# Two top-2 experts per token, chosen later: moving the choice of a group's experts from the group before into its own shared part

## The chip, the cores and the metric

The kernel runs on one core of a Trainium2 chip. The metric is the device time of one execution in microseconds (us), the median of several. Five engines work side by side, each through its own list of instructions in order: TensorE (PE, matrix products), VectorE (DVE), ScalarE (ACT), GpSimd (POOL) and SyncE (SP, which issues most transfers). An instruction waits for semaphores that other engines raise; whatever stands behind it on its engine waits with it.

## What is computed

The input x is 32 sequences of 128 steps with 128 features. Four residual layers follow each other. Cut to what matters:

```python
# 1 gated recurrence over the steps, as a product of retentions
f, i = sigmoid(x @ Wf.T + bf), sigmoid(x @ Wi.T + bi)
fn, inn = f / (f + i + eps), i / (f + i + eps)
x1 = x + recurrence(fn, inn * (x @ Wh.T + bh), cond)
# 2 two shared experts and the best 2 of 8 routed experts
s = sigmoid(concat(x1, cond) @ W_router.T)
idx = top_k(s + router_bias, 2)
gates = s[idx] / sum(s[idx])
shared = sum(silu(x1 @ w1[e].T) * (x1 @ w3[e].T) @ w2[e].T for e in 2) / 2
routed = sum(gates[e] * (gelu(x1 @ r1[e].T) @ r2[e].T) for e in 8)
x2 = x1 + (shared + routed) / 4
# 3 a linear layer whose matrix has a low-rank part of its own for each sequence, 4 a masked gain
x3 = x2 + gelu(x2 @ W_eff[b].T + bias)
out = x3 + mask * x3
```

## The kernel before

The data lies feature by step: a group is 4 sequences, a tile of 128 features x 512 steps, and there are 8 groups, 0 to 7. All eight routed experts are computed for every step and weighted by a gate that is zero for those not chosen. The order on each engine is written out by hand; nothing is scheduled by a program. The work of one group g is spread over these pieces (lines of the kernel before in brackets):

- **The chain.** PE multiplies x by the three gate matrices two groups ahead (`gates_pre`, L934); ACT takes the two sigmoids (`sigmoids`, L281: `forget`, `inp`); POOL adds them (`gate_total`, L470); ACT takes log and exp for the inverse of that sum (`inverses`, L300); DVE makes `inp_cand` (`candidates`, L569); POOL makes `new_info` (L446); DVE makes `forget_norm` and `rate` (`normalize`, L490), then two scans (`suffix_product` L496, `decay_product` L502); POOL `scaled` (L451) and `x_decay` (L458); DVE a third scan (`scaled_sum`, L559) and the tile x1 (`residual1`, L564). x1 is split into a rounded high part on ACT and the rest on POOL (`split_x1`, L331 and L465), since the products with x1 run as three passes over halves of the numbers (`split_product`, L910).
- **The choice.** PE multiplies x1 by the router (`route`, L1023), ACT takes the sigmoid (`scores`, L322), and DVE does a transpose, 23 steps on at most 128x32 numbers, and a transpose (`turn_scores` L576 to `gates_out` L650). Each small step waits for the one before. SP writes the gates to memory and reads them back spread over all 128 partitions, in four transfers of two experts each (`spread_gates`, L226).
- **The shared part.** Four pairs of products (`shared_up`, L990), ACT's silu (L335), DVE's product `h_shared` (`shared`, L656), and four products down into the sum bank (`shared_down`, L1014).
- **The experts.** Eight times: product up (`up`, L1032), ACT's gelu (L350), DVE's product with the gate (`expert`, L662: `h_gated`), product down into the same sum bank (`expert_down`, L1051). Expert e + 5 goes up behind the down product of expert e, since only five banks are free.
- **The rest.** `residual2` (L680) adds the sum bank to x1, `lowrank` (L951) and `effective` (L687) make the matrix of layer 3, `linear` (L1057) applies it, `residual3` (L697) and ACT's `output` (L369) finish the group.

PE goes through `step(g)` (L1067): `shared_up(g, 1)`, `linear(g - 1)`, `shared_up(g, 2)` and `(g, 3)`, `shared_down(g, 0)` and `(g, 1)`, `gates_pre(g + 2)`, `route(g + 1)`, the other two `shared_down`, five `up`, then the eight `expert_down` with the other three `up` between them. The first pair of the next group, `lowrank(g + 1)` and `shared_up(g + 1, 0)`, stands ahead of down product 6.

DVE alternates `start(g)` (L831), which holds the shared part and the chain of group g + 1, and `experts(g)` (L851), which holds the eight gated products and, between them, the choice of group g + 1. So the gates of a group are ready a whole group ahead, except for groups 0 and 1: group 0 has its choice in `first_step` (L776), and group 1 has it in `second_start` (L808) among its own shared part and the chain of group 2. SP's order is `store(g - 2)`, `load_lowrank(g + 1)`, `spread_gates(g)`.

`forget` is one buffer: the sigmoid of group g + 2 waits until `normalize` of group g + 1 has read it (L283).

## Time and profile before

| what | value |
|---|---|
| median of 3 runs | 233.6 us (233.37 to 234.06) |
| the profiled execution | 235.71 us, of which 233.9 us are the span from the first to the last instruction |
| PE / DVE / ACT / POOL busy | 95% / 78% / 64% / 20% of the span |
| PE's granted clock | 0.99 of full speed over the span |
| chain that ended last | PE 58%, DVE 24%, DMA 8%, issue 5%, ACT 3% |
| table loads on ACT | 34 of 1.28 us |
| transfers of gates | 32 of 512 KB |

The first column of a timeline row is the start in us from the beginning of the span, the second the time until the piece ended. A note in square brackets tells how long the engine was idle before the piece, and who released it. L669 and the like are lines of the kernel. Matmul rows overlap, since products are pipelined; how long a product holds PE is read from the distance of two starts. Below, su(g,0) is the first pair of group g, `shared_up(g, 0)`, and down(g,0) its first `expert_down`.

### The profile page before, as it was taken

How to read it: one execution, taken by the hardware profiler on the slowest of the kernel's cores; microseconds unless marked ns; L12 is line 12 of the kernel's file. 1: busy time of each engine (PE TensorE's matmuls, PEld its weight loads, DVE VectorE, ACT ScalarE, POOL GpSimd, SP SyncE). 2: the span in 40 equal slices, each digit the busy share in tenths (PEclk: the TensorE clock that was granted, in tenths of full speed). 3: DMA queues.
4: the chain of work that ended last, by engine and by line, in shares of the span. 5: the costliest groups of instructions: out<-in, count | busy, mean ns of one | idle time of the engine just before them, and what ended most of it. 6: DMA issues, size and time to landing. Idle time of an engine off the chain costs nothing.

```text
span 233.9 us, 2882 instructions
## 1 busy us (share of the span) xinstructions
PE 223.3 (95%) x862; PEld 137.7 (59%) x862; DVE 182.0 (78%) x432; ACT 149.6 (64%) x257; POOL 45.9 (20%) x41
## 2 busy tenths in 40 slices
PE   8799999987989899999999999999999999999994
PEld 8476455454454576647565766557665756476752
DVE  2894989999789995989588976989597966932544
ACT  2975976832797448684886568675878468425741
POOL 0001042632300323024400442024401330000000
PEclk9979999999999999999999999999999999999999
DMA  6970073000280039001560029002650049002801
GB/s 184 352 265 0 10 247 142 1 0 0 71 302 1 0 90 322 34 0 50 147 251 0 1 84 335 24 3 64 167 214 0 0 125 319 1 0 100 322 37 52
DMA packets 10129, 25.25 MB, mean 108 GB/s; under 512 B 1408, under 2 KB 3456, under 8 KB 9984
## 3 DMA queue, kind: packets, MB, share of 16 engines
q1 hardware_dynamic: 9680, 24.78, 31.4%
q10 hardware_dynamic: 432, 0.27, 0.4%
q8 instruction: 7, 0.11, 0.2%
q14 instruction: 10, 0.08, 0.1%
HBM read 22.42 MB, written 2.62 MB: 107 GB/s over the span
## 4 chain that ended last, share of the span: by engine, by line
PE 58%; DVE 24%; DMA 8%; issue 5%; ACT 3%; SPq 1%; DVEq 0%; ACTq 0%
PE bank L1054 15%; PE bank L1021 8%; PE bank L912 7%; PE bank L913 7%; PE bank L914 7%; DVE h_gated L669 5%; DMA gates<-gate_dram 4%; DMA gate_dram<-gate_T 2%; DVE h_shared L659 2%; DMA small<-in_small 2%; PE two_banks L1063 2%; DVE forget_norm L492 2%; PE two_banks L962 1%; PE bank L918 1%; ACT L271 1%
## 5 line engine op out<-in xcount | busy, mean ns | idle before, releaser
L1054 PE MATMUL bank<-h_gated,w_down 128*128 128x512 f32 x128 | 62.8, 599 | 2.0 <-DVE h_gated L669 1.7
L912 PE MATMUL bank<-x_hi,w_hi 128*128 128x512 f32 x105 | 57.9, 551 | 0.6 <-DVE h_shared L659 0.6
L352 ACT ACTIVATE bank<-bank 128x512 f32<-128x512 f32 x56 | 32.7, 593 | 22.5 <-PE bank L914 21.8
L669 DVE TENSOR_TENSOR h_gated<-bank,gates 128x512 f32<-128x512 f32 x56 | 37.3, 682 | 10.2 <-DMA gates<-gate_dram 6.2
L271 ACT ACT_TABLE_LOAD x34 | 43.6, 1283 | 1.3 <-PEq L1182 0.7
L913 PE MATMUL bank<-x_hi,w_lo 128*128 128x512 f32 x105 | 41.7, 397 | 0.0
L914 PE MATMUL bank<-x_lo,w_hi 128*128 128x512 f32 x105 | 41.4, 395 | 0.0
L1054 PEld LDWEIGHTS bank<-h_gated,w_down 128*128 128x128 f32 x128 | 23.4, 189 | 19.7 <-issue 9.1
L341 ACT ACTIVATE silu<-bank 128x512 f32<-128x512 f32 x24 | 14.2, 597 | 28.7 <-PE bank L914 25.7
L1021 PE MATMUL bank<-h_shared,w_down 128*128 128x512 f32 x64 | 30.8, 604 | 0.6 <-DVE h_shared L659 0.6
L912 PEld LDWEIGHTS bank<-x_hi,w_hi 128*128 128x128 f32 x105 | 19.8, 189 | 15.4 <-issue 11.2
L913 PEld LDWEIGHTS bank<-x_hi,w_lo 128*128 128x128 f32 x105 | 19.8, 189 | 11.9 <-issue 9.3
L659 DVE SCALAR_TENSOR_TENSOR h_shared<-silu,bank 128x512 f32<-128x512 f32 x32 | 21.5, 672 | 3.2 <-ACT silu L341 3.1
L449 POOL TENSOR_TENSOR new_info<-inp_cand,inv_sum 128x512 f32<-128x512 f32 x7 | 9.8, 1395 | 68.9 <-ACT inv_sum L306 68.9
L914 PEld LDWEIGHTS bank<-x_lo,w_hi 128*128 128x128 f32 x105 | 19.7, 188 | 4.7
L1021 PEld LDWEIGHTS bank<-h_shared,w_down 128*128 128x128 f32 x64 | 11.6, 189 | 11.9 <-issue 9.4
L573 DVE SCALAR_TENSOR_TENSOR inp_cand<-bank,small,inp 128x512 f32<-128x512 f32 x7 | 5.2, 746 | 12.4 <-PE bank L948 8.2
L474 POOL TENSOR_TENSOR gate_sum<-forget,inp 128x512 f32<-128x512 f32 x7 | 9.9, 1415 | 22.6 <-DVE x L557 16.0
L467 POOL TENSOR_TENSOR x_lo<-x,x_hi 128x512 fp32r<-128x512 f32 x7 | 9.0, 1287 | 21.9 <-ACT x_hi L333 21.9
L561 DVE TENSOR_TENSOR_SCAN scaled_cum<-scan_mask,scaled 128x516 f32<-128x516 f32 x7 | 12.4, 1772 | 0.0
L455 POOL TENSOR_TENSOR scaled<-suffix,new_info 128x512 f32<-128x512 f32 x7 | 8.3, 1192 | 18.8 <-DVE suffix L499 18.8
L462 POOL TENSOR_TENSOR x_decay<-decay,x_all 128x512 f32<-128x512 f32 x7 | 8.3, 1190 | 13.3 <-DVE decay L506 13.3
(147 smaller groups left out, 316.7 us busy)
## 6 DMA issues: line engine op xcount, KB each, us to landing
gates<-gate_dram SPq DMA_DIRECT2D x32, 512.0 KB, 5.5
out_T<-out_sb SPq DMA_DIRECT2D x7, 256.0 KB, 2.0
x_all<-in_xT SPq DMA_DIRECT2D x1, 1280.0 KB, 9.7
u_in<-in_uD SPq DMA_DIRECT2D x8, 128.0 KB, 3.3
x_all<-in_xT SPq DMA_DIRECT2D x3, 256.0 KB, 4.7
w_raw<-in_r1T SPq DMA_DIRECT2D x1, 512.0 KB, 6.0
w_down<-in_r2T SPq DMA_DIRECT2D x1, 512.0 KB, 7.6
gate_dram<-gate_T SPq DMA_DIRECT2D x8, 64.0 KB
```

The costliest lines, as they stand in the source:

```text
L271: nc.scalar.preload_act_table_set(name)
L341: nc.scalar.activation(silu[s % 2][:], PAIRS[s][0][:], ACT.Silu).then_inc(silu_ready, 1)
L352: nc.scalar.activation(UP[e][:], UP[e][:], ACT.Gelu).then_inc(gelu_ready, 1)
L474: nc.gpsimd.tensor_tensor(gate_sum[:], forget[:], inp[:], ALU.add).then_inc(gate_sum_ready, 1)
L561: nc.vector.tensor_tensor_scan(scaled_cum[:], scan_mask[:], scaled[:], 0.0, ALU.mult, ALU.add)\
L659: nc.vector.scalar_tensor_tensor(h_shared[:, s, :], silu[s % 2][:], 1.0 / SHARED, PAIRS[s][1][:], ALU.mult, ALU.mult).then_inc(h_shared_re ...
L669: tt(h_gated[k % NH][:], UP[e][:], gates[g % 2][:, e * N:(e + 1) * N], ALU.mult).then_inc(h_gated_ready, 1)
L912: nc.tensor.matmul(out, w_hi[:, w, :], hi, start=True, stop=False)
L913: nc.tensor.matmul(out, w_lo[:, w, :], hi, start=False, stop=False)
L914: return nc.tensor.matmul(out, w_hi[:, w, :], lo, start=False, stop=True)
L1021: nc.tensor.matmul(ACC[:], w_down[:, s, :], h_shared[:, s, :], start=(s == 0), stop=False)
L1054: nc.tensor.matmul(ACC[:], w_down[:, SU + e, :], h_gated[k % NH][:], start=False, stop=(e == E - 1))\
```

## The change

It moves four things and adds one buffer:

1. **DVE.** `second_start` is gone. In groups 1 to 7, `start(g)` now holds the group's own choice, among `effective`, `residual2` and the `h_shared` products, and behind it `normalize` and `suffix_product` of group g + 1. `experts(g)` begins with `candidates(g + 2)`, `decay_product` and `scaled_sum` of group g + 1, then gated product 0, `residual1(g + 1)`, and the other gated products. In group 0, `scaled_sum`, `residual1` and the split of the shared weights (`shared_low`) each stand one gated product later.
2. **PE.** From group 1 on, `lowrank`, `shared_up(g + 1, 0)` and then `route(g + 1)` stand ahead of down product 3, where the first two stood ahead of 6 and the route behind `gates_pre`.
3. **ACT.** From group 1 on, the high part of x1(g + 1) is taken behind gelu 4 instead of behind the silus, and the score sigmoid behind the eighth gelu, under a table load of its own.
4. **POOL.** `gate_total(g + 2)` stands ahead of `split_x1(g + 1)`.
5. **Two buffers for `forget`**, one for even and one for odd groups; the wait on `normalize` is now for the group two before.

```diff
-        forget = sb("forget", [128, N])
+        forget = [sb(f"forget{p}", [128, N]) for p in range(2)]
...
             def sigmoids(g):
                 act.wait_ge(gates_mm, 3 * g + 1)
-                act.wait_ge(forget_norm_ready, g)
+                if g >= 2:
+                    act.wait_ge(forget_norm_ready, g - 1)
...
                 if g == 0:
                     load_table("natural_log_exp_and_others")
                     inverses(1)
-                elif nxt:
-                    split_x1(g + 1)
-                if nxt:
+                if g + 2 < GROUPS:
                     load_table("sigmoid_and_others")
-                    if g + 2 < GROUPS:
-                        sigmoids(g + 2)
-                    if g >= 1:
-                        scores(g + 1)
+                    sigmoids(g + 2)
                 load_table("gelu_and_others")
...
+                    if e == 4 and g >= 1 and nxt:
+                        split_x1(g + 1)
...
                 if g == 0:
                     split_x1(1)
+                if nxt:
                     load_table("sigmoid_and_others")
-                    scores(1)
+                    scores(g + 1)
...
                 add_x(g + 1)
-                split_x1(g + 1)
                 if g + 2 < GROUPS:
                     gate_total(g + 2)
+                split_x1(g + 1)
...
                 expert(0, 2)
+                expert(0, 3)
                 scaled_sum(1)
-                expert(0, 3)
+                expert(0, 4)
                 residual1(1)
-                expert(0, 4)
                 expert(0, 5)
                 expert(0, 6)
+                expert(0, 7)
                 shared_low()
-                expert(0, 7)
...
             def start(g):
...
+                turn_scores(g)
+                top_first(g)
+                one_first(g)
                 effective(g)
+                top_second(g)
+                residual2(g - 1)
+                shared(g, 0)
+                one_second(g)
+                chosen_sum(g)
+                shared(g, 1)
+                chosen_inverse(g)
+                chosen_gates(g)
+                gates_out(g)
                 if nxt:
                     normalize(g + 1)
...
                 if nxt:
-                    turn_scores(g + 1)
-                    top_first(g + 1)
-                    one_first(g + 1)
+                    decay_product(g + 1)
+                    scaled_sum(g + 1)
                 expert(g, 0)
                 if nxt:
-                    top_second(g + 1)
+                    residual1(g + 1)
...
-                if g >= 1 and nxt:
-                    route(g + 1)
                 shared_down(g, 2)
...
-                    if e == 6 and nxt:
+                    if e == (3 if g >= 1 else 6) and nxt:
                         lowrank(g + 1)
                         shared_up(g + 1, 0)
+                        if g >= 1:
+                            route(g + 1)
                     expert_down(g, e)
```

On DVE, around the point where the gates leave (`gate_T`), before: the last gated products of group 1 and the start of group 2. The gates here are those of group 2.

```order
L648 TENSOR_TENSOR gate_cols<-gate_a,even 128x4x8
L669 TENSOR_TENSOR h_gated<-bank,gates 128x512
L654 STREAM_TRANSPOSE gate_T<-gate_cols 128x128
L669 TENSOR_TENSOR h_gated<-bank,gates 128x512 x2
L674 TENSOR_TENSOR w_gate_lo<-w_gate,w_gate_hi 128x384
L678 TENSOR_TENSOR x_lo<-x_all,x_hi 128x512
L693 SCALAR_TENSOR_TENSOR w_eff<-two_banks,w_lin 128x512
L492 TENSOR_TENSOR forget_norm<-forget,inv_sum 128x512
L494 TENSOR_SCALAR rate<-forget_norm 128x4x128
L499 SCALAR_TENSOR_TENSOR suffix<-rate,pad_one 128x516
L684 SCALAR_TENSOR_TENSOR x<-bank,x_1 128x512
L659 SCALAR_TENSOR_TENSOR h_shared<-silu,bank 128x512
```

And with the change, in the same group: the end of the choice of group 2, in its own shared part, up to its first gated product.

```order
L647 TENSOR_TENSOR gate_cols<-gate_a,even 128x4x8
L653 STREAM_TRANSPOSE gate_T<-gate_cols 128x128
L491 TENSOR_TENSOR forget_norm<-forget,inv_sum 128x512
L493 TENSOR_SCALAR rate<-forget_norm 128x4x128
L658 SCALAR_TENSOR_TENSOR h_shared<-silu,bank 128x512
L498 SCALAR_TENSOR_TENSOR suffix<-rate,pad_one 128x516
L658 SCALAR_TENSOR_TENSOR h_shared<-silu,bank 128x512
L572 SCALAR_TENSOR_TENSOR inp_cand<-bank,small,inp 128x512
L502 COPY carry<-small 128x4
L505 SCALAR_TENSOR_TENSOR decay<-rate,carry 128x516
L560 SCALAR_TENSOR_TENSOR scaled_cum<-scan_mask,scaled 128x516
L668 TENSOR_TENSOR h_gated<-bank,gates 128x512
```

The gates used to leave DVE two gated products before the end of the group before; now nine instructions stand between them and the first product that needs them, the last three of the chain of the next group.

On PE, at the end of group 1 before: the last `up` (three passes), three down products, `lowrank` and the first pair of group 2, and the last two down products.

```order
L912 MATMUL bank<-x_hi,w_hi 128x512
L913 MATMUL bank<-x_hi,w_lo 128x512
L914 MATMUL bank<-x_lo,w_hi 128x512
L1054 MATMUL bank<-h_gated,w_down 128x512 x3
L962 MATMUL two_banks<-u_in,v_in 128x256 x2
L912 MATMUL bank<-x_hi,w_hi 128x512
L913 MATMUL bank<-x_hi,w_lo 128x512
L914 MATMUL bank<-x_lo,w_hi 128x512
L912 MATMUL bank<-x_hi,w_hi 128x512
L913 MATMUL bank<-x_hi,w_lo 128x512
L914 MATMUL bank<-x_lo,w_hi 128x512
L1054 MATMUL bank<-h_gated,w_down 128x512 x2
```

With the change, the same stretch:

```order
L929 MATMUL two_banks<-u_in,v_in 128x256 x2
L879 MATMUL bank<-x_hi,w_hi 128x512
L880 MATMUL bank<-x_hi,w_lo 128x512
L881 MATMUL bank<-x_lo,w_hi 128x512
L879 MATMUL bank<-x_hi,w_hi 128x512
L880 MATMUL bank<-x_hi,w_lo 128x512
L881 MATMUL bank<-x_lo,w_hi 128x512
L995 MATMUL bank<-x_0,small 32x128 x4
L1021 MATMUL bank<-h_gated,w_down 128x512 x5
```

Three down products moved behind the first pair of the next group, and the route of the next group came in between.

On ACT, behind the gelus of group 1, before (the silus of group 2 follow):

```order
L352 ACTIVATE bank<-bank 128x512 x4
L271 ACT_TABLE_LOAD
L302 ACTIVATE log_sum<-gate_sum,eps_col 128x512
L306 ACTIVATE inv_sum<-log_sum 128x512
L271 ACT_TABLE_LOAD
```

and with the change:

```order
L334 ACTIVATE x_hi<-x_0 128x512
L353 ACTIVATE bank<-bank 128x512 x3
L271 ACT_TABLE_LOAD
L329 ACTIVATE score_rows<-bank,route_cond 128x128
L271 ACT_TABLE_LOAD
L303 ACTIVATE log_sum<-gate_sum,eps_col 128x512
L307 ACTIVATE inv_sum<-log_sum 128x512
L271 ACT_TABLE_LOAD
```

One more table load and the score sigmoid stand between the gelus and the log; it is so in groups 1 to 5, while in group 6 the load only moves. SP's list is the same in both kernels.

## Rows read from the trace of the kernel before

**Rows 1.** Busy time by stage, cut at su(g,0): stretch, length, PE, PEld, DVE, ACT, POOL, clock.

```profile
44.44:75.75 31.31, 27.97 (x101) 15.34 (x99) 27.83 (x77) 18.87 (x32) 6.86 (x7) 1.00 0.21 70
...
102.46:128.33 25.87, 25.87 (x103) 16.43 (x102) 21.56 (x49) 18.15 (x32) 6.24 (x5) 1.00 0.31 101
180.06:204.71 24.65, 24.33 (x95) 14.50 (x93) 20.14 (x47) 15.17 (x27) 4.95 (x4) 1.00 0.33 106
204.71:233.90 29.19, 25.76 (x96) 16.50 (x94) 12.37 (x25) 12.53 (x29) 0.00 (x0) 0.98 0.28 102
```

**Rows 2.** Chain that ended last, in order of time: start, us, what.

```profile
19.44 0.40 PE bank L1028 x8
...
48.22 0.70 DVE forget_norm L492
...
59.52 2.50 DMA gate_dram<-gate_T
62.03 4.32 DMA gates<-gate_dram
...
114.75 0.35 PE bank L1028 x8
...
125.19 2.57 PE bank L1054 x6
```

**Rows 3.** Timeline of PE: a down product of group 1, places in groups 3 and 6.

```profile
67.29 1.12 PE L1054 MATMUL bank<-h_gated,w_down 128*128 128x512 f32 x2 [1.06 <-DVE h_gated L669]
...
103.97 1.88 PE L1054 MATMUL bank<-h_gated,w_down 128*128 128x512 f32 x4
...
107.08 1.05 PE L1063 MATMUL two_banks<-x,w_eff 128*128 128x128 f32 x8
...
120.35 1.02 PE L1054 MATMUL bank<-h_gated,w_down 128*128 128x512 f32 x2
...
190.20 0.43 PE L1028 MATMUL bank<-x,small 128*32 128x128 f32 x8
```

**Rows 4.** Timeline of DVE in group 0: the choice with two h_shared products inside.

```profile
20.26 0.31 DVE L580 STREAM_TRANSPOSE score<-score_rows 128x128 f32<-128x128 f32 x1 [2.65 <-ACT score_rows L328]
...
22.63 0.69 DVE L659 SCALAR_TENSOR_TENSOR h_shared<-silu,bank 128x512 f32<-128x512 f32 x1
...
26.35 0.68 DVE L659 SCALAR_TENSOR_TENSOR h_shared<-silu,bank 128x512 f32<-128x512 f32 x1
```

**Rows 5.** Groups of instructions by line, DVE: count, busy us, mean ns, idle before.

```profile
L659 DVE SCALAR_TENSOR_TENSOR h_shared<-silu,bank 128x512 f32<-128x512 f32 x32 | 21.5, 672 | 3.2 <-ACT silu L341 3.1
...
L506 DVE TENSOR_TENSOR_SCAN decay<-rate,carry 128x516 f32<-128x516 f32 x7 | 8.6, 1232 | 0.2
```

**Rows 6.** Timeline of POOL at the end of group 0.

```profile
41.44 1.27 POOL L467 TENSOR_TENSOR x_lo<-x,x_hi 128x512 fp32r<-128x512 f32 x1 [3.02 <-ACT x_hi L333]
42.67 2.25 POOL L474 TENSOR_TENSOR gate_sum<-forget,inp 128x512 f32<-128x512 f32 x1
```

**Rows 7.** Timeline of DVE: the shared weights' split, and a scan in group 3.

```profile
42.41 1.38 DVE L761 TENSOR_TENSOR w_lo<-w_raw,w_hi 128x1024 fp32r<-128x1024 f32 x1
...
109.36 1.86 DVE L561 TENSOR_TENSOR_SCAN scaled_cum<-scan_mask,scaled 128x516 f32<-128x516 f32 x1
```

**Rows 8.** Timeline of ACT behind the gelus of group 3.

```profile
125.83 1.28 ACT L271 ACT_TABLE_LOAD   x1
127.13 0.72 ACT L302 ACTIVATE log_sum<-gate_sum,eps_col 128x512 f32<-128x512 f32 x1
127.88 0.63 ACT L306 ACTIVATE inv_sum<-log_sum 128x512 f32<-128x512 f32 x1
```

**Rows 9.** Timeline of SP in group 3: gates written, gates read back.

```profile
110.64 0.57 SPq L228 DMA_DIRECT2D gate_dram<-gate_T  x1
...
113.48 1.75 SPq L234 DMA_DIRECT2D gates<-gate_dram  x4
```

**Rows 10.** The tile of gates, whole span: from a transfer's issue to its landing.

```profile
DMA to landing us min/median/max: 3.8/5.5/7.8
```

More of the change, by code:

```diff
@@ L274, in first_sigmoids @@
                 act.wait_ge(part(h, half_gates, gates_mm), 1)
-                nc.scalar.activation(forget[:, side(h)], FIRST_GATES[h][0][:, 0:HALF], ACT.Sigmoid, bias=biases[:, 0:1])\
+                nc.scalar.activation(forget[0][:, side(h)], FIRST_GATES[h][0][:, 0:HALF], ACT.Sigmoid, bias=biases[:, 0:1])\
                     .then_inc(part(h, half_forget, forget_ready), 1)
@@ L282, in sigmoids @@
                 act.wait_ge(gates_mm, 3 * g + 1)
[L283 to L284 removed]
+                if g >= 2:
+                    act.wait_ge(forget_norm_ready, g - 1)
+                nc.scalar.activation(forget[g % 2][:], gate_banks(g)[0][:], ACT.Sigmoid, bias=biases[:, 0:1])\
                     .then_inc(forget_ready, 1)
@@ L510, in first_total @@
                 dve.wait_ge(part(h, half_inp, inp_ready), 1)
-                tt(gate_sum[:, side(h)], forget[:, side(h)], inp[:, side(h)], ALU.add)\
+                tt(gate_sum[:, side(h)], forget[0][:, side(h)], inp[:, side(h)], ALU.add)\
                     .then_inc(part(h, half_sum, gate_sum_ready), 1)
@@ L521, in first_normalize @@
                 dve.wait_ge(part(h, half_inv, inv_sum_ready), 1)
-                tt(forget_norm[:, side(h)], forget[:, side(h)], inv_sum[:, side(h)], ALU.mult)\
+                tt(forget_norm[:, side(h)], forget[0][:, side(h)], inv_sum[:, side(h)], ALU.mult)\
                     .then_inc(part(h, half_norm, forget_norm_ready), 1)
@@ L798, in first_step @@
                 expert(0, 2)
+                expert(0, 3)
                 scaled_sum(1)
-                expert(0, 3)
+                expert(0, 4)
                 residual1(1)
-                expert(0, 4)
                 expert(0, 5)
                 expert(0, 6)
+                expert(0, 7)
                 shared_low()
-                expert(0, 7)
-            def second_start():
-                turn_scores(1)
-                top_first(1)
-                one_first(1)
-                effective(1)
-                top_second(1)
-                normalize(2)
-                residual2(0)
-                suffix_product(2)
-                one_second(1)
-                shared(1, 0)
-                chosen_sum(1)
-                chosen_inverse(1)
-                decay_product(2)
-                shared(1, 1)
-                chosen_gates(1)
-                scaled_sum(2)
-                shared(1, 2)
-                gates_out(1)
-                residual1(2)
-                shared(1, 3)
-                mask_gain()
             def start(g):
@@ L834, in start @@
                     x_low(g + 2)
+                turn_scores(g)
+                top_first(g)
+                one_first(g)
                 effective(g)
+                top_second(g)
[7 more added lines that the diff above has]
+                gates_out(g)
                 if nxt:
                     normalize(g + 1)
-                    suffix_product(g + 1)
-                residual2(g - 1)
-                shared(g, 0)
-                if nxt:
-                    decay_product(g + 1)
-                shared(g, 1)
-                if nxt:
-                    scaled_sum(g + 1)
                 shared(g, 2)
                 if nxt:
-                    residual1(g + 1)
+                    suffix_product(g + 1)
                 shared(g, 3)
+                if g == 1:
+                    mask_gain()
             def experts(g):
```

25 lines of the change are left out of this document (5 added, 20 removed).

## The prediction

> **What bounds the kernel now.** I read the page first: PE is busy 95% of the span and stands for 58% of the chain that ended last, DVE for 24%, transfers for 8%. So I cut the span at su(g,0) and asked where the length of a group differs [rows 1]. Group 3, 102.46 to 128.33, takes 25.87 us and PE is busy for all of it, at full clock: that is PE's pace, and reordering can't shorten it. Group 1 takes 31.31 us with PE busy for 27.97, group 2 takes 26.71 (75.75 to 102.46), group 6 takes 24.65. So about 6 us can be had, nearly all of them in group 1. There the chain of waits runs through the gates: the choice leaves DVE at 59.5, the gates take 2.50 us into memory and 4.32 us back [rows 2], and PE's first expert product down starts at 67.29 behind a wait on DVE [rows 3]. Elsewhere I expect little.
>
> I count time within a group from su(g,0). In dense group 3 [rows 3], the two down products behind su(3,0) start at 103.97 (1.51), `linear` at 107.08 (4.62), the gate products end at 114.75 (12.29) [rows 2], down(3,0) starts at 120.35 (17.89).
>
> **The path that the change sets, in a group from 2 on.** PE does the same work, but route (0.35) and three more down products (2.57 [rows 2]) stand inside, 2.92 together: `linear` is due at 7.54, the gate products end at 15.2 (the route left its place behind them), and down(g,0) is due at 17.89 + 2.57 = 20.46. All gates of the group must now be made in that time.
> - Scores. In group 0 the transpose on DVE begins 0.82 after route's start [rows 2, 4]; here route starts at 1.51, so 2.33. The extra table load, 1.28 [rows 8], runs between the last gelu and the end of route, so I cost it at nothing; its cover is su(g,0), and without it scores would come up to 1.28 late.
> - Choice. From 20.26 to 26.35 in group 0 are 6.09 us, less two `h_shared` of 0.60 each (a product is issued every 0.60 though it lasts 0.67 [rows 5]): 4.9, of which 2.37 lie ahead of the first `h_shared` [rows 4]. So 2.33 + 2.37 + 0.6 (`effective`) = 5.3. Here POOL interferes: log load, log and exp, 2.68 [rows 8], follow the scores, so `new_info` runs from about 5.0 to 6.3, and small steps with two operands in memory stop. That POOL and DVE exclude each other shows in group 0 [rows 6, 7]: DVE's split of weights, issued at 42.41 while POOL ran until 42.71, ended at 43.79, and POOL's next sum, begun at 42.67, took 2.25 instead of 1.27. So 6.4, which is also when the five down products end; then `residual2`, two `h_shared` and the other 2.5 of the choice: the gates leave DVE at 11.1. x2 is there at 7.0, half a us ahead of `linear`.
> - Transfers. 2.84 from issue to read-back in group 3 [rows 9], 4.32 for the first pair [rows 2]: gates at 18.3.
> - DVE meanwhile: `normalize` 0.70 [rows 2] and 0.45 for the rate, `h_shared`, a scan (1.15 to the next issue of 1.23 [rows 5]), `h_shared`: 14.6. Then `candidates` waits for the gate products: 15.3 to 16.0. `decay_product` until 17.4, `scaled_sum` until 19.2 at the contended 1.86 [rows 7], gated product 0, as long as an `h_shared` [rows 5]: 19.8. Due 20.46, so 0.6 to spare, and the gates themselves 0.9 ahead of their use.
> - x1(g+1) follows at about 20.5, its high part on ACT behind gelu 4 (whose product up stands just ahead of down(g,0), so about 22), its low part on POOL some 2 us later with a run of 1.27 [rows 6], against su(g+1,0) at 25.87: about 2 us to spare. The second `forget` buffer removes a wait that ends ahead of a table load: free, as is the other order on POOL.
>
> So from group 2 on I expect PE's pace, 25.87, and take 0.1 us a group for waits that I don't see, between nothing and 1.3 (the scan held through two POOL instructions, below); I take the value near nothing because DVE got in after one in the nearest rows [rows 6, 7].
>
> **The sum**, against the profiled 233.9.
> - su(1,0): 44.44 before. It waits for DVE's split of weights, which before collided with POOL [rows 6, 7] and now has one gated product more ahead of it. Between 43.8 and 44.7 by how long POOL holds up the scan; 44.1, nearer the early end, since `gate_total` is out of the way of the split.
> - Group 1: the choice no longer shares DVE with the chain of group 2. By the same steps the gates leave 8.5 after su(1,0), at 52.6 instead of 59.5, land at 59.4, and the first gated product, behind the scans, ends at 62.0: down(1,0) at 62.1. PE alone would be there at 44.1 + 17.89 - 0.35 = 61.6. Before: 67.29.
> - su(2,0): from down to su in group 3 are 128.33 - 120.35 = 7.98, less the three down products: 62.1 + 5.4 = 67.5.
> - su(6,0): four groups of 25.97: 171.4.
> - su(7,0): group 6 has no gate products, so its route, which stood behind them, came at 190.20 - 180.06 = 10.14 instead of 12.29 [rows 3]: 2.15 less, 23.7. The down products of `h_shared` come earlier too, the last of them due at 12.29 + 0.35 + 0.86 + 2.57 - 2.15 = 13.9, and `h_shared` 3 is there at 14.6 to 14.7: 0.8 lost, 195.9.
> - End: 29.19 before [rows 1], plus 2.92 for what now stands behind su(7,0), plus 0.5, since without gate products down(7,0) is due at 20.46 - 2.15 = 18.3 and its gated product, behind gates that land 0.1 to 0.2 earlier there, ends at 18.8: 228.5.
>
> The gain is 5.4 us. The profiled execution, 235.71 with 1.8 us around its span, lies 2.1 above the median of 233.6; against the median the time is **228.2**.
>
> **A rule against the change.** A table load lasts 1.28 us and the next instruction starts 0.02 behind it [rows 8]; the sum uses that. The Trainium skill, "ScalarE: Activation LUTs", section "What ACT_TABLE_LOAD costs", adds a drain of some 1.38 us to each load, 2.66 in all for a switch; the trace shows no such drain. By that page the three switches would bring the gates some 3.3 us later, and the time would be some 242 us (an estimate).
>
> **Rivals.**
> - Small waits in every group: DVE has little slack between 2.3 and 19.8, and any of `residual2`, `h_shared`, `scaled_sum` may be 0.3 to 0.8 late for PE in groups 1 to 5. For it speaks that DVE is busy 21.56 of 25.87 [rows 1] and now in one piece. 5 x 0.5 more: **230.7**. Chance 0.19.
> - The scan waits out two POOL instructions: `gate_total` now stands right behind `x_decay`, both while `scaled_sum` wants the ports. If POOL keeps them, the gated product ends 1.85 later, at 21.65: 1.2 late in groups 2 to 5, 1.85 in group 1 which has no slack. That is 6.6 less the 0.4 taken above, **234.4**, no change or just slower. Against it: DVE got in between two [rows 6, 7]. The Trainium skill, "SBUF — State Buffer", section "Who interferes with whom", has it that of the two whoever issues first holds the shared ports for the whole instruction; the trace agrees (0.30 us of waiting on DVE, 1.1 on POOL). Chance 0.04, half on either side.
> - Gates too late, slower than before: each group from 2 on now waits for its own gates, with no group of lead. Transfers of gates took 3.8 to 7.8 us to land [rows 10]. Being 1.5 late costs groups 2 to 5 nothing (19.8 against 18.3), but groups 6 and 7 pay all of it; from x = 1.9 on, with 2x + 4(x - 1.5), the 5.4 are gone. At 3 us late: 6.0 + 6.0 + 1.1 in group 1 (61.3 against 59.4) = 13.1, **241.3**. For it: a first pair at the median of 5.5 would be 1.2 late. Against it: the queue order is the same, and the first pair is issued first. The same lateness would come from ACT, where three table loads now stand in series between gelus and silus, if each held it an us longer than its row; against that, nothing stands between load and next instruction [rows 8]. Transfers 0.08, loads 0.01; of the 0.09, 0.03 for about 1.9 late, no change.
> - My forecast keeps 0.68. That the gates don't come earlier in group 1 at all is excluded by the order of instructions; only how much is open, and the first rival holds that.
>
> **The numbers.** About 0.3% (0.7 us) is what a measurement of this kernel can tell from no change. Faster: 0.68 + 0.19 = 0.87; within 0.3%: 0.02 + 0.03 = 0.05; slower: 0.02 + 0.06 = 0.08. The range goes from 226.7 (228.2 less 0.3 for su(1,0) at 43.8, 0.4 for no waits, 0.8 for no late `h_shared` 3) to 231.5, which takes in most of the first rival and leaves out about 0.18.
>
> **What would show it.** Right: gates leave DVE near 52.6 in group 1 and 11.1 after each su(g,0) after that; down(1,0) near 62; groups 2 to 5 at 25.9 to 26.0 us with PE busy throughout; 39 table loads. Wrong: waits of PE on `h_gated` in groups 2 to 5 (whose releaser tells scan from transfer), groups above 26.5, or group 1 still waiting for transfers.

## The result, and the profile after

The change makes the kernel 1.4% faster: 230.71 us, the median of six executions (229.88 to 231.68), beside 233.49 for the kernel before on the same chip; the ratio is 0.9859, with a 95% interval of 0.9829 to 0.9889. The forecast was 228.2 with a range of 226.7 to 231.5, so direction and range held and 2.5 us of the expected gain did not come. The profiled execution took 231.68 us, its span 229.9, 4.0 less than before; the forecast had 228.5 for it.

| us from the start of the span | before | forecast | after |
|---|---|---|---|
| su(1,0) | 44.44 | 44.1 | 43.68 |
| gates of group 1 leave DVE (end of `gate_T`) | 59.5 | 52.6 | 52.17 |
| down(1,0) | 67.29 | 62.1 | 61.49 |
| su(2,0) | 75.75 | 67.5 | 67.33 |
| su(6,0) | 180.06 | 171.4 | 171.85 |
| su(7,0) | 204.71 | 195.9 | 196.84 |
| end of the span | 233.9 | 228.5 | 229.9 |

Busy time of the changed kernel by stage, cut at su(g,0) like [rows 1] (the stretch, its length, then the engines in the order of the first line):

```profile
core 0: us, PE busy (x) PEld busy (x) DVE busy (x) ACT busy (x) POOL busy (x), PEclk, DMA share, GB/s
43.68:67.33 23.65, 23.48 (x85) 14.54 (x85) 21.83 (x50) 16.22 (x27) 7.02 (x5) 1.00 0.28 92
67.33:93.45 26.12, 26.10 (x103) 16.36 (x102) 21.71 (x50) 19.45 (x33) 7.07 (x5) 1.00 0.31 100
...
171.85:196.84 24.99, 24.32 (x95) 14.53 (x93) 19.53 (x47) 16.36 (x29) 5.82 (x4) 1.00 0.30 104
196.84:229.90 33.06, 29.15 (x110) 17.62 (x108) 17.20 (x51) 15.52 (x33) 0.00 (x0) 0.99 0.26 90
```

Group 1 fell from 31.31 to 23.65; 2.92 of that is PE work that now stands behind su(2,0), so 4.74 are gained. su(1,0) gave 0.76, group 2 another 0.59 (26.71 to 26.12). Groups 3 to 5 lost 0.26 each against 25.87, group 6 lost 0.34, and the end, less the same 2.92, 0.95. Together: 6.09 - 2.07 = 4.0.

The timeline of DVE shows the transposes of groups 1 and 2 at whose ends the gates leave; that of ACT shows, behind su(2,0), the added table load and the score sigmoid:

```profile
51.86 0.31 DVE L653 STREAM_TRANSPOSE gate_T<-gate_cols 128x128 f32<-128x128 f32 x1
...
78.37 0.31 DVE L653 STREAM_TRANSPOSE gate_T<-gate_cols 128x128 f32<-128x128 f32 x1
```

```profile
67.40 1.28 ACT L271 ACT_TABLE_LOAD   x1
69.42 0.37 ACT L329 ACTIVATE score_rows<-bank,route_cond 128x128 f32<-128x128 f32 x1 [0.73 <-PE bank L995]
69.80 1.28 ACT L271 ACT_TABLE_LOAD   x1
```

`gate_T` begins 11.04 behind su(2,0), so the gates leave at 11.35 (forecast 11.1). The load ends 0.73 before the route does: it costs nothing.

The timeline of PE shows the down products on which the time turns: the first two of group 1, the first two of group 2 with the product behind each, then shared_down 3 of group 6, down(6,0) and down(7,0):

```profile
61.49 1.02 PE L1021 MATMUL bank<-h_gated,w_down 128*128 128x512 f32 x2
...
63.38 1.13 PE L1021 MATMUL bank<-h_gated,w_down 128*128 128x512 f32 x2 [0.17 <-DVE h_gated L668]
...
87.76 1.02 PE L1021 MATMUL bank<-h_gated,w_down 128*128 128x512 f32 x2
88.21 0.80 PE L879 MATMUL bank<-x_hi,w_hi 128*128 128x512 f32 x1
...
89.51 1.12 PE L1021 MATMUL bank<-h_gated,w_down 128*128 128x512 f32 x2
90.07 0.80 PE L879 MATMUL bank<-x_hi,w_hi 128*128 128x512 f32 x1
...
186.61 1.13 PE L988 MATMUL bank<-h_shared,w_down 128*128 128x512 f32 x2 [0.58 <-DVE h_shared L658]
...
191.33 1.13 PE L1021 MATMUL bank<-h_gated,w_down 128*128 128x512 f32 x2
...
215.84 1.12 PE L1021 MATMUL bank<-h_gated,w_down 128*128 128x512 f32 x2 [0.47 <-DVE h_gated L668]
```

Where [rows 3] have a wait of 1.06 ahead of down(1,0), there is none. But the second down product is late in groups 1 to 5: in group 2 it stands 1.75 behind down(2,0), where the kernel before has 1.56 or 1.57 in groups 2 to 5; and a product that starts late holds PE for 0.56 until the next one, where the others take 0.45. That is 0.18 + 0.10 = 0.28, all of the 0.26. In group 1 it stands 1.89 behind, which makes 0.33 + 0.10 = 0.43. Why it is late shows on DVE and POOL in group 2:

```profile
83.72 1.23 DVE L505 TENSOR_TENSOR_SCAN decay<-rate,carry 128x516 f32<-128x516 f32 x1
84.87 1.21 DVE L560 TENSOR_TENSOR_SCAN scaled_cum<-scan_mask,scaled 128x516 f32<-128x516 f32 x1
85.99 0.67 DVE L668 TENSOR_TENSOR h_gated<-bank,gates 128x512 f32<-128x512 f32 x1
87.16 1.69 DVE L566 TENSOR_TENSOR x<-scaled_cum,x_decay 128x512 f32<-128x512 f32 x1 [0.51 <-POOL x_decay L461]
88.78 1.27 DVE L668 TENSOR_TENSOR h_gated<-bank,gates 128x512 f32<-128x512 f32 x2
```

```profile
85.03 2.03 POOL L461 TENSOR_TENSOR x_decay<-decay,x_all 128x512 f32<-128x512 f32 x1 [2.30 <-DVE decay L505]
87.02 1.28 POOL L473 TENSOR_TENSOR gate_sum<-forget,inp 128x512 f32<-128x512 f32 x1
```

`scaled_sum` now stands directly behind `decay`, so it begins 0.16 ahead of POOL's `x_decay` and runs at 1.21, where [rows 7] had 1.86; it is `x_decay` that takes 2.03. `residual1` waits 0.51 for it, and by then `gate_total` has begun and holds it: 1.69 us for an instruction of 0.68. The second gated product waits behind `residual1`.

### The profile page after: what moved, and what is told of

Read it like the earlier page. It is cut to its first block, busy times and chain, and to the rows that moved or that the text cites. A ratio compares the mean times of both kernels' runs of the same rounds, so it can differ in the third digit from the quotient of the medians.

```text
span 229.9 us, 2874 instructions
## 1 busy us (share of the span) xinstructions
PE 222.1 (97%) x862; PEld 138.0 (60%) x862; DVE 178.8 (78%) x432; ACT 156.9 (68%) x262; POOL 50.7 (22%) x41
## 4 chain that ended last, share of the span: by engine, by line
PE 72%; DVE 13%; DMA 8%; issue 3%; ACT 3%; DVEq 0%
PE bank L1021 23%; PE bank L879 9%; PE bank L880 8%; PE bank L881 8%; PE bank L988 8%; DMA gates<-gate_dram 4%; DVE h_gated L668 3%; DVE h_shared L658 2%; DMA small<-in_small 2%; DMA gate_dram<-gate_T 2%; PE two_banks L1030 2%; PE two_banks L908 2%; PE two_banks L929 2%; PE bank L885 1%; PE bank L908 1%
## 5 line engine op out<-in xcount | busy, mean ns | idle before, releaser
L1021 PE MATMUL bank<-h_gated,w_down 128*128 128x512 f32 x128 | 61.9, 603 | 0.8 <-DVE h_gated L668 0.6
L668 DVE TENSOR_TENSOR h_gated<-bank,gates 128x512 f32<-128x512 f32 x56 | 36.1, 677 | 11.1 <-ACT bank L353 5.6
L988 PE MATMUL bank<-h_shared,w_down 128*128 128x512 f32 x64 | 30.0, 593 | 0.6 <-DVE h_shared L658 0.6
L879 PEld LDWEIGHTS bank<-x_hi,w_hi 128*128 128x128 f32 x105 | 19.8, 188 | 14.7 <-issue 9.2
L880 PEld LDWEIGHTS bank<-x_hi,w_lo 128*128 128x128 f32 x105 | 19.8, 189 | 12.0 <-issue 9.3
L461 POOL TENSOR_TENSOR x_decay<-decay,x_all 128x512 f32<-128x512 f32 x7 | 13.4, 1909 | 15.6 <-DVE decay L505 15.6
L566 DVE TENSOR_TENSOR x<-scaled_cum,x_decay 128x512 f32<-128x512 f32 x7 | 10.3, 1465 | 2.5 <-POOL x_decay L461 2.5
L683 DVE SCALAR_TENSOR_TENSOR x<-bank,x 128x512 f32<-128x512 f32 x7 | 4.8, 691 | 7.2 <-PE bank L1021 7.1
```

What stands on the lines that cost most here:

```text
L461: nc.gpsimd.tensor_tensor(seq(x_decay), seq(decay)[:, :, 1:PAD], seq(x_all[:, cols(g)]), ALU.add)\
L566: tt(seq(x1[g % 2]), seq(scaled_cum)[:, :, 1:PAD], seq(x_decay), ALU.add).then_inc(x1_ready, 1)
L668: tt(h_gated[k % NH][:], UP[e][:], gates[g % 2][:, e * N:(e + 1) * N], ALU.mult).then_inc(h_gated_ready, 1)
L879: nc.tensor.matmul(out, w_hi[:, w, :], hi, start=True, stop=False)
L880: nc.tensor.matmul(out, w_lo[:, w, :], hi, start=False, stop=False)
L988: nc.tensor.matmul(ACC[:], w_down[:, s, :], h_shared[:, s, :], start=(s == 0), stop=False)
```

## The experiments

My theory: the gain comes from group 1 alone, and what was lost again are three things, the late second gated product in groups 1 to 5, a late h_shared 3 in group 6, and late gates in groups 6 and 7. Rivals: the gates or their transfers are late in every group; PE's longer way around the moved pair costs it; the second buffer or the moves in groups 2 to 7 are what pays.

All runs, stretches from their profiles (groups 2 to 5 is the mean of the four; the last column takes the end of the span to a tenth and is good to 0.05). The ratio is to the kernel before, run beside each on the same chip; kernels that ran on different chips are best compared by it.

| kernel | median us | ratio to before (95%) | su(1,0) | group 1 | groups 2 to 5 | group 6 | su(7,0) to end |
|---|---|---|---|---|---|---|---|
| changed | 230.71 | 0.9859 (0.9829 to 0.9889) | 43.68 | 23.65 | 26.13 | 24.99 | 33.06 |
| changed, again | 230.32 | 0.9863 (0.9828 to 0.9898) | 42.16 | 23.67 | 26.13 | 24.63 | 32.51 |
| residual1 later | 228.41 | 0.9777 (0.9748 to 0.9806) | 42.22 | 23.24 | 25.84 | 25.06 | 32.73 |
| gate_total back | 228.45 | 0.9790 (0.9758 to 0.9823) | 41.19 | 23.79 | 25.84 | 24.96 | 33.20 |
| decay first | 228.73 | 0.9772 (0.9747 to 0.9797) | 42.18 | 23.23 | 25.84 | 25.20 | 32.64 |
| group 1 undone | 233.93 | 1.0016 (0.9992 to 1.0040) | 42.76 | 27.92 | 26.13 | 24.63 | 32.76 |
| one forget buffer | 230.51 | 0.9855 (0.9827 to 0.9884) | 42.65 | 23.66 | 26.13 | 24.69 | 32.56 |
| gates later | 230.68 | 0.9859 (0.9816 to 0.9903) | 41.65 | 23.54 | 26.13 | 25.11 | 32.56 |
| h_shared 3 first | 228.84 | 0.9782 (0.9751 to 0.9813) | 42.09 | 23.25 | 25.84 | 25.09 | 33.01 |
| gates sooner | 227.05 | 0.9727 (0.9691 to 0.9764) | 41.29 | 23.22 | 25.84 | 24.64 | 32.30 |
| both of these | 227.57 | 0.9726 (0.9695 to 0.9757) | 41.73 | 23.22 | 25.84 | 25.27 | 32.33 |
| low-rank load first | 226.90 | 0.9694 (0.9667 to 0.9720) | 41.49 | 23.23 | 25.84 | 24.36 | 32.27 |

### The changed kernel again

> The changed kernel once more, beside the others on one chip. 230.7 us by its median so far (229.9 to 231.7), 0.986 of the kernel before. If the spread between single executions comes from the start of the program, the spans differ by what the stretch up to su(1,0) lasts and by nothing behind it: the granted clock of 10 to 15 us (0.66 in the two profiles so far) is then near 1 in a profile whose span is about 228, and su(1,0) comes 1 to 1.5 us earlier than 43.68. If it comes from transfers, su(1,0) stays and groups 6 and 7 differ.

The windows from 10 to 15 us, first in the first profile of the changed kernel, then in this one (the clock is the third number from the right):

```profile
10.00:15.00 5.00, 4.81 (x11) 2.31 (x12) 4.60 (x13) 4.43 (x12) 0.00 (x0) 0.66 1.06 336
```

```profile
10.00:15.00 5.00, 4.87 (x26) 3.46 (x27) 4.62 (x12) 4.43 (x11) 0.00 (x0) 1.00 1.05 349
```

At 0.66 PE does 11 products in these 5 us, at 1.00 it does 26. su(1,0) came 1.52 earlier, groups 1 to 5 are the same within 0.02, group 6 is 0.36 and group 7 some 0.5 shorter. So both expectations hold in part: single executions differ by the clock near the start and by how the gates land in groups 6 and 7, and 2.4 us between two spans (229.9 and 227.5) say nothing of a change. Stretches by group do, since groups 2 to 5 repeat to 0.02.

### residual1 one gated product later

```diff
                 expert(g, 0)
+                expert(g, 1)
                 if nxt:
                     residual1(g + 1)
-                expert(g, 1)
                 expert(g, 2)
```

> residual1(g + 1) behind gated product 1 instead of ahead of it, in groups 1 to 6. Theory (ports): in groups 1 to 5 residual1 waits 0.51 us for x_decay and is then held by gate_total (1.69 instead of 0.68), so gated product 1 is late, and down(g,1) comes 0.18 late and 0.10 more go in the restart, 0.28 a group. Then down(g,1) stands 1.57 behind down(g,0) instead of 1.75, groups 2 to 5 take 25.85 to 25.9 instead of 26.13, residual1 falls to a mean of about 0.7, and the time falls by 1.1 to 1.4 us, to 229.3 to 229.6. Rival (gates): the loss of 0.26 a group comes from gates or transfers that land late, and nothing changes: 230.5 to 230.9. Rival (order of PE): the longer way of PE around the moved pair and route costs it, groups stay at 26.1.

228.41, 1.9 below the changed kernel on the same chip, and the two intervals do not touch. Groups 2 to 5 take 25.84, the second down product stands 1.56 behind the first, group 1 takes 0.43 less: 0.43 + 4 x 0.295 = 1.6 us. That is more than the 1.1 to 1.4 that I expected, since group 1 paid 0.43 and not 0.28; what is left of the 1.9, 0.3 us, is no more than single executions differ by. Another expectation missed: `residual1` is as long as before.

```profile
84.12 1.26 DVE L668 TENSOR_TENSOR h_gated<-bank,gates 128x512 f32<-128x512 f32 x2
85.30 1.68 DVE L566 TENSOR_TENSOR x<-scaled_cum,x_decay 128x512 f32<-128x512 f32 x1
```

It is still held by `gate_total`, but now nothing that PE wants soon stands behind it. So it was its place that cost, and both rivals fall: the gates, and PE's way around the moved pair, are unchanged here.

### gate_total back behind split_x1

```diff
-                if g + 2 < GROUPS:
-                    gate_total(g + 2)
                 split_x1(g + 1)
+                if g + 2 < GROUPS:
+                    gate_total(g + 2)
```

> Only part 4 of the change undone: gate_total(g + 2) again behind the low part of x1(g + 1) on POOL. Theory (ports): residual1 still waits 0.5 us for x_decay but is not held by gate_total, 0.68 us long, so gated product 1 ends 1.0 earlier and is on time: groups 2 to 5 at 25.85 to 25.95, time 1.0 to 1.4 us less, 229.3 to 229.7. gate_total then runs about 25 us behind su(g,0), and the log of group g + 2 waits for it for some tenths at most, which the silus hide. Rival (gates): no change. Rival (part 4 was needed): the log load and the silus behind it come late, shared products wait, and the time rises by over 0.5 us.

228.45, below the 229.3 to 229.7 that I expected, groups 2 to 5 at 25.84 again: the same loss removed from POOL's side. DVE in group 2:

```profile
84.82 0.69 DVE L566 TENSOR_TENSOR x<-scaled_cum,x_decay 128x512 f32<-128x512 f32 x1 [0.51 <-POOL x_decay L461]
85.43 1.28 DVE L668 TENSOR_TENSOR h_gated<-bank,gates 128x512 f32<-128x512 f32 x2
```

`residual1` still waits its 0.51 for `x_decay`, and then takes 0.69. So part 4 of the change, which I had costed at nothing, cost some 1.2 us in groups 2 to 5. In group 1 the old place is not free either: the group takes 23.79, 0.55 more than with residual1 later. `gate_sum` runs there from 39.96 for 2.27 and holds a small step of the choice, which takes 0.94 instead of 0.19:

```profile
41.34 0.94 DVE L612 TENSOR_TENSOR biased<-score,small 128x32 f32<-128x32 f32 x1
```

The log of group 2 waits 0.64 for `gate_sum` as well.

### decay ahead of candidates

```diff
-                if g + 2 < GROUPS:
-                    candidates(g + 2)
                 if nxt:
                     decay_product(g + 1)
+                if g + 2 < GROUPS:
+                    candidates(g + 2)
+                if nxt:
                     scaled_sum(g + 1)
```

> From the changed kernel, decay_product(g + 1) ahead of candidates(g + 2) in groups 1 to 5, so that the next scan no longer stands right behind decay and POOL's x_decay is issued first. Theory (of the two, whoever issues first runs at its own length and the other is held): x_decay falls from 2.03 to 1.2 us, scaled_sum rises from 1.21 to 1.7 to 1.9, both in groups 2 to 5; residual1 finds x_decay done, and gate_total, issued while the scan runs, is held instead and ends before it matters or holds residual1 less: down(g,1) comes 1.56 behind down(g,0), groups 2 to 5 take 25.85, time 1.0 to 1.6 less than the changed kernel, 228.8 to 229.6. Rival (DVE's scan always goes first, whatever the order): scaled_sum stays at 1.2 and x_decay at 2.0.

228.73, just under the expected range, groups 2 to 5 at 25.84. DVE and POOL in group 2:

```profile
82.66 1.80 DVE L560 TENSOR_TENSOR_SCAN scaled_cum<-scan_mask,scaled 128x516 f32<-128x516 f32 x1
84.38 0.66 DVE L668 TENSOR_TENSOR h_gated<-bank,gates 128x512 f32<-128x512 f32 x1
84.96 1.13 DVE L566 TENSOR_TENSOR x<-scaled_cum,x_decay 128x512 f32<-128x512 f32 x1
```

```profile
82.18 1.19 POOL L461 TENSOR_TENSOR x_decay<-decay,x_all 128x512 f32<-128x512 f32 x1 [1.37 <-DVE decay L505]
83.33 2.21 POOL L473 TENSOR_TENSOR gate_sum<-forget,inp 128x512 f32<-128x512 f32 x1
```

With 0.48 of a lead for `x_decay` the lengths change sides: the scan 1.80 instead of 1.21, `x_decay` 1.19 instead of 2.03, and `gate_sum`, issued while the scan was waiting, 2.21 instead of 1.28. In both orders whoever issues first runs at its own length; the rival that the scan always goes first falls.

### The order of group 1 undone

DVE's `second_start` of the kernel before is put back for group 1 alone, and the chain of group 2 is left out of `experts(1)`:

```diff
...
             first_step()
-            for g in range(1, GROUPS):
+            second_start()
+            experts(1)
+            for g in range(2, GROUPS):
```

> DVE's order of group 1 as before (choice of group 1 among the h_shared products and the whole chain of group 2, then the gated products alone); all else as changed. Theory: the whole gain comes from group 1, whose gates now leave DVE at 51.9 instead of 59.5. With them leaving at about 58.7 (59.5 less the 0.76 by which su(1,0) is earlier), down(1,0) comes at 66.5 instead of 61.49, and the time rises by 4.8 to 5.1 us, to 235.3 to 235.8, above the kernel before: what the other groups got costs 1.5 to 2 us. Rival: half or more of the gain comes from the moves in groups 2 to 7 (the pair ahead of down product 3, the gates made in their own group); then the time rises by 1 to 2.5 us only, to 231.7 to 233.2.

233.93, no different from the kernel before (1.0016, 0.9992 to 1.0040). Groups 1 and 2:

```profile
42.76:70.68 27.92, 24.57 (x84) 14.29 (x85) 22.29 (x50) 16.31 (x27) 6.18 (x5) 1.00 0.23 78
70.68:96.81 26.13, 26.11 (x104) 16.37 (x102) 21.69 (x50) 19.45 (x33) 7.08 (x5) 1.00 0.28 100
```

```profile
57.49 0.30 DVE L653 STREAM_TRANSPOSE gate_T<-gate_cols 128x128 f32<-128x128 f32 x1
```

```profile
65.17 1.12 PE L1046 MATMUL bank<-h_gated,w_down 128*128 128x512 f32 x2 [1.21 <-DVE h_gated L668]
```

`gate_T` begins 14.73 behind su(1,0) instead of 8.18, and group 1 takes 4.27 more (27.92 against 23.65); everything behind it keeps its length. The 4.27 are three terms: down(1,0) comes 22.41 behind su(1,0) instead of 17.81, 4.60 more; it now starts late itself, 0.10 more; and the second down product is no longer late, 0.43 less, which I had left out. The median rose by 3.6, less than the 4.8 to 5.1 I expected; the 0.7 between the median and the stretch is not accounted for. The rival falls: without group 1, all the other moves together bring nothing, nor do they cost the 1.5 to 2 us that I expected. That the order of group 1 alone, put into the kernel before, would bring the whole gain is not shown; no run tried it.

### One forget buffer

```diff
-        forget = [sb(f"forget{p}", [128, N]) for p in range(2)]
+        forget = [sb("forget", [128, N])] * 2
...
-                if g >= 2:
-                    act.wait_ge(forget_norm_ready, g - 1)
+                act.wait_ge(forget_norm_ready, g)
```

> From the changed kernel, part 5 undone: one buffer for forget, whose sigmoid waits for normalize of the group before. Theory (as predicted, the buffer is free): from group 1 on normalize(g + 1) ends 12.2 behind su(g,0) and ACT comes to the sigmoid at 13 or later, no wait; in group 0 the sigmoid of group 2 waits for normalize(1) and the gelus start up to 0.6 later. Time within 0.7 us of the changed kernel (230.3 to 230.7). Rival (the buffer is a main part of the gain): the gelus of group 0 or of every group start late, the time rises by over 1.5 us.

230.51 and the same stretches from su(1,0) on. In group 0 the sigmoid does wait, 1.33, and PE waits 0.39 for the first gated product; with su(1,0) at 42.65, inside the 41.19 to 42.76 of the runs at full clock, no cost can be told. The buffer is free, as forecast.

### Gates later

```diff
-                gates_out(g)
                 if nxt:
                     normalize(g + 1)
+                gates_out(g)
```

> From the changed kernel, gates_out behind normalize(g + 1): the gates of groups 1 to 6 leave 1.15 us later (0.70 and 0.45 by DVE's rows), those of group 7, where nothing is normalized, as before. Theory (gates have slack only in groups 2 to 5): su(3,0), (4,0) and (5,0) stay 26.1 us or less apart, since PE does not need gated product 0 until 20.43 behind su(g,0) and has it at 19.3; a gated product 0 that starts up to 1.0 later still makes it, and residual1 behind it may even find gate_total done. Groups 1 and 6 pay, 0.5 and 1.1 us. Time +0.5 to +1.6, 230.9 to 232.0. Rival (the gates bound every group): each of groups 1 to 6 pays 1.15, the time rises by 6 to 7 us, to 236 to 238.

No change by the median, where I expected 0.5 to 1.6 us more. Groups 2 to 5 keep 26.13, so a delay of 1.15 is free there, as the prediction's rival on late gates said. DVE in group 2:

```profile
84.97 0.69 DVE L668 TENSOR_TENSOR h_gated<-bank,gates 128x512 f32<-128x512 f32 x1 [1.02 <-ACT bank L353]
85.57 1.15 DVE L566 TENSOR_TENSOR x<-scaled_cum,x_decay 128x512 f32<-128x512 f32 x1
```

The first gated product now waits 1.02 (the gelu named had long been done; it is the gates), and `residual1` behind it is held for only 1.15. What hides the delay is the second down product, late in any case: down(2,0) itself starts 0.09 later here, and the second one is as late as before. Group 1 paid nothing, where I expected 0.5, and group 6, at 25.11, is 0.12 or 0.48 above the two profiles of the changed kernel, where I expected 1.1.

### h_shared 3 first, gates sooner, and both

All three stand on the kernel with `residual1` later. The first moves the scan `suffix_product` of group 6 behind h_shared 3. The second changes SP's order and cuts the first read-back in two:

```diff
             for g in range(2, GROUPS):
+                spread_gates(g)
                 store(g - 2)
                 if g + 1 < GROUPS:
                     load_lowrank(g + 1)
-                spread_gates(g)
...
-                for q in range(E // 2):
+                for e in range(2):
+                    one = gate_dram[g, e:e + 1].rearrange("e t -> (e t)")
+                    sp.dma_start(gates[g % 2][:, e * N:(e + 1) * N],
+                                 one.partition_broadcast(128)).then_inc((gates_loaded[g % 2][0], first_odd[g % 2])[e], 16)
+                for q in range(1, E // 2):
...
-                if e % 2 == 0:
+                if e == 1:
+                    dve.wait_ge(first_odd[g % 2], 16 * (g // 2 + 1))
+                elif e % 2 == 0:
```

> From the kernel with residual1 later (228.4): in group 6 alone h_shared 3 ahead of the scan suffix_product. Theory: shared_down 3 of group 6 no longer waits its 0.58 us; but the gates of group 6 land just in time for a PE that is 0.58 late, so part of it comes back as a wait of down(6,0) on the gates. Group 6 takes 24.4 to 24.8 instead of 25.06, time 0.2 to 0.7 less, 227.7 to 228.2. Rival (the wait was hidden anyway, all of it comes back): no change, group 6 at 25.0.

228.84: no gain, my expectation failed and its rival held. PE's waits in group 6, in the kernel with `residual1` later and then here:

```profile
183.56 1.12 PE L988 MATMUL bank<-h_shared,w_down 128*128 128x512 f32 x2 [0.58 <-DVE h_shared L658]
...
188.37 1.13 PE L1021 MATMUL bank<-h_gated,w_down 128*128 128x512 f32 x2 [0.19 <-DVE h_gated L668]
```

```profile
188.28 1.12 PE L1023 MATMUL bank<-h_gated,w_down 128*128 128x512 f32 x2 [1.04 <-DVE h_gated L668]
```

The 0.58 in front of shared_down 3 became part of a wait of 1.04 for the gates. In group 6 the gates bound, and h_shared 3 was hidden under them.

> From the kernel with residual1 later (228.4): SP stores the gates and reads them back ahead of the output and the low-rank load, and the first pair is read back as two transfers of 256 KB, so that gated product 0 waits for its own half alone. Theory: the read-back in group 6 is issued 14.0 behind su(6,0) instead of 14.8, and half the size lands 0.5 to 1.2 us sooner; the waits of down(6,0) and down(7,0) on h_gated (0.19 and 0.17 to 0.58 in the trace) go, groups 2 to 5 do not change. Time 0.3 to 1.0 less, 227.4 to 228.1. Rival (the landing is a fixed delay, not bytes): one more transfer to issue makes the later pairs late by 0.4, no change or 0.3 us more.

227.05, below the expected range. The first gated product of group 7 starts 3.43 behind the read-back's issue (4.1 with the pair in one transfer), PE waits on h_gated nowhere, group 6 takes 24.64 and the end 32.30. The end is 32.27 to 32.33 in all three kernels with the read-back cut in two, and 32.51 to 33.20 in the nine profiles without it. Group 6 says less, since it took 24.63 once without. SP's order and the cut were not tried apart. Now it is the 0.59 of h_shared 3 that is left in group 6.

> Both of the last two edits together on the kernel with residual1 later: 226.9 to 227.6, 1 us or more below 228.4, since each edit removes the wait that the other one would leave in group 6. Rival (something else bounds groups 6 and 7): not below 227.9.

227.57, inside the expected range by its number and under the rival's 227.9, but 0.84 and not 1 us below 228.41, and no better than the edit of SP alone (227.05 on the same chip). The mechanism that I expected failed: group 6 takes 25.27, with a new wait in it.

```profile
192.94 0.70 PE L938 MATMUL two_banks<-u_in,v_in 32*128 32x256 f32 x4 [0.85 <-DMA v_in<-in_vT]
```

My own SP order had put the low-rank load of group 7 behind the gates of group 6; PE now came there early enough to wait 0.85 for it.

### The low-rank load first

SP's order becomes `load_lowrank(g + 1)`, `spread_gates(g)`, `store(g - 2)`; all other edits stay.

> As the kernel with all edits (227.6), but SP issues the low-rank load first, then stores and reads back the gates, then the output. Theory: the 0.85 us that PE waited there for v_in ahead of su(7,0) were the price of having put that load behind the gates; they go, group 6 takes 24.2 to 24.5 instead of 25.27, groups 2 to 5 stay at 25.84, and the time is 226.3 to 227.0. Rival (the wait on v_in hid a wait for gates or x1): group 6 stays at 24.6 or more, no better than 227.05.

226.90, 3.1% below the kernel before and 1.7% below the changed one. Groups 2 and 6 and the end:

```profile
64.72:90.56 25.84, 25.84 (x104) 16.45 (x102) 21.62 (x50) 19.46 (x33) 7.08 (x5) 1.00 0.31 101
168.07:192.43 24.36, 24.05 (x95) 14.60 (x93) 19.83 (x47) 16.45 (x29) 5.82 (x4) 1.00 0.28 101
192.43:224.70 32.27, 28.88 (x110) 17.71 (x108) 17.27 (x51) 15.52 (x33) 0.00 (x0) 1.00 0.27 92
```

The wait for v_in is gone and 0.31 for the gates is left in group 6. This is the version to keep, though the medians can't tell it from the 227.05 above (the intervals of the ratios overlap); for it speaks its group 6, the shortest of the changed kernels.

## Why the prediction was right, and where it was not

**Where the gain is.** Right, and shown: group 1, by the order of DVE. Undoing that order alone takes all of it back, with the other moves left in. The forecast said down(1,0) at 62.1 and su(2,0) at 67.5; they came at 61.49 and 67.33.

**Scores and choice.** Right to 0.3: the gates leave 11.35 behind su(2,0), forecast 11.1. The table load is hidden with 0.73 to spare. The rule of the Trainium skill, "ScalarE: Activation LUTs", section "What ACT_TABLE_LOAD costs", by which a drain of some 1.38 us comes on top of each load, would have made the time some 242 us (an estimate); the 39 loads of the changed kernel took 50.0 us in all, 1.28 each.

**DVE meanwhile: the step that failed.** I followed DVE up to gated product 0 ("19.8. Due 20.46"; it was there at 19.33) and then followed x1 to its reader, the next su ("2 us to spare"), but not what is queued behind `residual1` on DVE: gated product 1. That one was late by 0.18 in groups 2 to 5 and cost 0.28 each with PE's late start; in group 1 it was late by 0.33 and cost 0.43. I had written 0.1 a group "for waits that I don't see"; it was 0.26, and three edits that each free this one instruction bring groups 2 to 5 to 25.84, just under the pace of the kernel before. Of the sum's miss 0.62 lie here, and 0.25 in group 1, where the 0.43 met a down(1,0) that came 0.19 earlier behind su(1,0) than forecast. One of my signs of being right failed with it: groups 2 to 5 took 26.13, not 25.9 to 26.0.

**Who holds whom.** I took the contended 1.86 for `scaled_sum` from the kernel before, where `h_shared` stands between `decay` and the scan, so that POOL's `x_decay` had begun. In the new order the scan follows `decay` directly and begins first. The Trainium skill, "SBUF — State Buffer", section "Who interferes with whom", has it that the pair of ports which the two share is an exclusive lock and that issue order decides who blocks; the traces agree, in both orders (1.21 and 2.03, or 1.80 and 1.19). My rival had the right pair, `x_decay` and `gate_total` back to back, but the wrong victim: not the scan waits them out, `residual1` does, and its price is 0.3 a group, not 1.2. What I held against that rival, that DVE got in between two POOL instructions [rows 6, 7], did not carry over: there DVE's split was already waiting when the first one ended, while `residual1` waits for `x_decay` itself and comes at 87.16, when `gate_total` has been running since 87.02.

**Part 4 costed at nothing.** Wrong: its place behind `x_decay` is what holds `residual1`. **Part 5 costed at nothing.** Right.

**Groups 6 and 7.** The mechanisms were right, the sizes not. Group 6: forecast 24.5, as 23.7 for PE and 0.8 for h_shared 3, with the gates just in time; measured 24.99. PE alone takes 23.95 (24.63 less 0.68 in the second profile, 24.36 less 0.41 in the last kernel), 1.89 less than groups 2 to 5 without waits, where I had taken off 2.15. h_shared 3 cost 0.68, its wait of 0.58 and 0.10 for the late start. Late gates cost another 0.35 in the first profile: its down(6,0) stands 19.48 behind su(6,0), 0.25 more than in the second, and starts late by that. SP issued the read-back 14.8 behind su(6,0) in the first and 14.0 in the second. The end: forecast 32.6, of which 0.5 were for gates; measured 33.06, and 32.51 in the second execution. SP's new order with the first read-back cut in two removes PE's wait for gates at the end and leaves 32.3.

**su(1,0).** 0.42 earlier than forecast. With the 0.25, 0.62, 0.49 and 0.46 lost afterwards this is the miss of 1.4 in the profiled span.

**From span to median.** The other 1.1 of the 2.5 come from here: I carried over that the profiled execution of before lies 2.1 above its median, and that of after lies 1.0 above its own. Both started with a clock of 0.66 between 10 and 15 us; between the two profiles of the changed kernel that goes with 1.52 us at su(1,0). None of the eleven later profiles did. What made up the rest of the spread between executions without that start (spans of 227.5 to 229.2 at a clock of 0.999 or more) is not settled: su(1,0) alone varies from 41.2 to 42.8 in the profiles at full clock, of kernels that differ little up to there, and the gates of groups 6 and 7 by half a us each.

**The rivals.** "Small waits in every group" gave 230.7 and came nearest: there was one wait, in five groups, with a single cause. That its number came out to the hundredths is luck: it had 0.5 a group where the waits cost 0.28 (0.43 in group 1), and 1.1 of its 2.5 were made up by the step from span to median. The range held because it had been drawn to take in most of this rival. "Gates too late" did not happen in groups 2 to 5, where even 1.15 more is free in the changed kernel (with `residual1` later it was not tried); it decides groups 6 and 7, at some tenths.

## What to carry to other kernels

When an instruction is moved between others on a busy engine, follow not only its own readers but whatever now stands behind it on that engine, up to the next thing that the bounding engine wants. When two engines exclude each other, find out from the order which of them issues first; a contended length read in one order does not hold in another. And a small wait on the bounding engine may hide a second one just behind it: remove both before judging either.

## What the runs showed of the hardware

- A matrix product that starts late costs more than its lateness: PE's next product starts 0.56 behind it instead of 0.45, so a second gated product late by 0.18 cost 0.28.
- The start of the program has two courses. PE at the gate products of group 1, in the first profile of the changed kernel and then in the second:

```profile
10.19 3.17 PE L908 MATMUL two_banks<-x_all,w_gate 128*128 128x512 f32 x4 [1.75 <-DVE w_eff L692]
```

```profile
10.13 1.96 PE L908 MATMUL two_banks<-x_all,w_gate 128*128 128x512 f32 x4 [1.07 <-DVE w_eff L692]
```

Behind an idle time of 1.75 (1.48 in the kernel before) the granted clock is 0.66 as a mean over 10 to 15 us, so much of that stretch ran at the level of 1.2 GHz; behind 1.07, and behind the 1.06 to 1.21 of the ten other later profiles, it stays at 1.00, 2.4 GHz. PE comes to the same wait earlier in the one than in the other (8.44 and 9.06). No run tried this on purpose.
- Half the bytes do not land in half the time: with 256 KB in place of 512 KB for the first read-back the first gated product of group 7 starts 3.43 us after the issue instead of 3.9 to 4.4.
